# Post-layernorm attention and feed-forward block: loads of x from row 2 on and stores of the output issued by ACT in place of SP

## The chip, the cores and the metric

The kernel runs on one core of one Trainium2 chip. Its metric is device time in microseconds (us) of one execution. Five engines work side by side and are held together only by semaphores: TensorE (PE), VectorE (DVE), ScalarE (ACT), GpSimd (POOL) and SyncE (SP). SP computes nothing; in the kernel before it issues every DMA.

## The reference

For each of 16 batch rows, x is a 512 x 128 matrix of float32. The block is linear attention with 16 heads of 8 channels, a residual and a layer norm, then an RWKV feed-forward part, a residual and a second layer norm. Cut to what matters:

```python
phi_q, phi_k = elu(split_heads(x @ Wq.T)) + 1, elu(split_heads(x @ Wk.T)) + 1
vh = split_heads(x @ Wv.T)
kv, zk = einsum('bhncd,bhnce->bhnde', phi_k, vh), phi_k.sum(axis=3)
# S_prev, Z_prev: sums of kv and zk over the chunks before
A = tril(einsum('bhncd,bhnsd->bhncs', phi_q, phi_k))
y = (A @ vh + phi_q @ S_prev) / (A.sum(-1) + phi_q @ Z_prev + 1e-6)
x = layernorm(x + y @ Wp.T + bp)
xr, xk = mu_r * x + (1 - mu_r) * x_prev, mu_k * x + (1 - mu_k) * x_prev
x = layernorm(x + sigmoid(xr @ W_r.T) * (square(relu(xk @ W_k.T)) @ W_v.T))
```

## The kernel before, in words

One batch row is the unit of work. It sits in SBUF as 128 partitions by four tiles of 128 tokens; attention works in 16 chunks of 32 tokens. The 16 rows go through a software pipeline written out by hand: each engine has its own loop over i, and in step i it works on several rows at once, each in a later stage (n = i, i - 1, i - 2 and so on). Inside a step the order of the blocks is the order of the source, so an engine that waits for a semaphore holds up all that stands behind it in its step.

What a row n passes through, with the lines that the prediction uses:

- SP loads x[n] into one of two halves of `x_sb` (`load_x`, L154). Rows 0 and 1 are loaded ahead of the loop. From row 2 on the load stands near the end of SP's step i = n (L194 to L198); it waits until PE has transposed row n - 2 (`xT_ps`, PE L578) and POOL has made `xb` of row n - 2, which is x plus a bias (`xb_ready`, POOL L251). Both read the half that the load writes over.
- PE transposes x (L578), ACT copies it out as `xT` (L329), PE multiplies by the weights (L600, L646), ACT reads the query and key products out as `r_z` and `e_z` (L302, L303), and DVE makes `phiT` of them (L450). ACT copies the transposed keys out as `k_tok` (L359).
- SP moves data inside SBUF with three groups of four DMAs a row: `v_blocks` (L177), `state_bd` (L185, after POOL has summed the states) and `q_by_j` (L193, after `phiT`).
- PE computes scores (L495), DVE masks them into `A_sb` (L387), PE applies them (L504) and adds the part of earlier chunks from `state_bd` (L516); DVE divides (L425 to L430) and masks `kv` (L440), and POOL sums `kv` over chunks into `state` (L268, L272).
- ACT copies y out transposed as `yT` (L322), PE projects it (L589), DVE adds `xb` (L406) and takes statistics (L394, L397), POOL makes the scale and the shift (`deviations`, L232 to L237), and ACT normalizes into `x1` (`normalize`, L290, called at L340).
- The feed-forward part: PE transposes x1 (L636), ACT copies it out as `x1T` and scales it twice into `mu_x` (L367, L368, L297), DVE mixes (L418, L462), PE multiplies (L548, L609), ACT takes relu and tanh (L317, L354), POOL squares (`k_act`, L284), PE multiplies (L542), DVE makes `rk` (L457), POOL adds `z2` (L279), statistics and deviations follow as before, and ACT normalizes into one of two halves of `o_sb` (L290, called at L312).
- SP stores `o_sb` into the output (L203) in its step i = n + 8, as the last block of the step. It waits for `o_ready` of the row and for the store of the row before.

In POOL's step the second layer norm's deviations of row i - 6 come first, then `xb` of row i - 1, then the first layer norm's deviations of row i - 3, then the sums of states, `z2` and `k_act`. In ACT's step `k_tok` (row i - 1) is the last block but one; `x1T` and the first `mu_x` (row i - 4) are the last, and the next step begins with the second `mu_x`, `r_z`, `e_z`, `o_sb`, `k_relu`, `yT` and `xT`.

Of the kernel before, what the change touches and what calls it, by code (L numbers as in the profile page):

```python
# [10 lines left out]
def postln_block_kernel(nc, x, Wq, Wk, Wv, Wp, bp, W_r, W_k, W_v, mu_r, mu_k, out):  # L11
# [3 lines left out]
    B, T, E = x.shape  # L15
# [10 lines left out]
    DMA = 16  # L26
    assert E == 128 and H * D == E and T == TT * E and G * J == H

    with ExitStack() as ctx:
# [121 lines left out]
        @block.sync  # L151
        def _(sp):
            def load_x(n):
                sp.dma_start(x_sb[:, n % 2, :, :], x[n, :, :].rearrange("(t p) f -> p t f", p=E)).then_inc(x_in[n % 2], DMA)  # L154

            weights = tuple(enumerate((Wq, Wk, Wv, Wp, W_r, W_k, W_v)))
            load_x(0)
            for k, w in weights[:3]:
                sp.dma_start(w_in[:, k, :], w[:, :]).then_inc(qkv_loaded, DMA)
            for k, w in weights[3:]:  # L160
                sp.dma_start(w_in[:, k, :], w[:, :]).then_inc(w_loaded, DMA)
            sp.dma_start(bias_row[:, :], bp.rearrange("(a f) -> a f", a=1).broadcast_to([E, E])).then_inc(w_loaded, DMA)
            sp.dma_start(mu[:, 0:1], mu_r.rearrange("(f a) -> f a", a=1)).then_inc(w_loaded, DMA)
            sp.dma_start(mu[:, 1:2], mu_k.rearrange("(f a) -> f a", a=1)).then_inc(w_loaded, DMA)
            load_x(1)

            for i in range(B + 8):
                n = i - 2
                if live(n):
                    if n == 0:  # L170
                        sp.wait_ge(zeros_ready, 4)
                    sp.wait_ge(v_ready, n + 1)
                    wait(sp, av_ps, n - 1)
                    wait(sp, v_in, NB * DMA * n)
                    for b in range(NB):
                        rows = slice(C * b, C * b + C)
                        sp.dma_start(v_blocks[rows, n % 2, :, 1 + b, :], v_blocks[rows, n % 2, :, 0, :]).then_inc(v_in, DMA)  # L177
                n = i - 3
                if live(n):
                    sp.wait_ge(state_ready, ADDS * (n + 1))  # L180
                    wait(sp, av_ps, n - 1)
                    wait(sp, state_in, G * DMA * n)
                    for g in range(G):
                        rows = slice(C * g, C * g + C)
                        sp.dma_start(state_bd[rows, n % 2, g % 2, :, :].rearrange("p c n -> p (c n)"),  # L185
                                     state[rows, :, :, :].rearrange("p t b n -> p (t b n)")[:, GV:NCH * GV]).then_inc(state_in, DMA)
                n = i - 2
                if live(n):
                    sp.wait_ge(phi_ready, n + 1)
                    wait(sp, A_ps, n - 1)  # L190
                    wait(sp, q_in, J * DMA * n)
                    for j in range(J):
                        sp.dma_start(q_by_j[j::J, n % 2, j, :], phiT[j::J, n % 2, 0, :]).then_inc(q_in, DMA)  # L193
                n = i  # L194
                if live(n) and n > 1:
                    sp.wait_ge(xT_ps, n - 1)
                    sp.wait_ge(xb_ready, n - 1)
                    load_x(n)  # L198
                n = i - 8
                if live(n):  # L200
                    sp.wait_ge(o_ready, n + 1)
                    wait(sp, out_done, DMA * n)
                    sp.dma_start(out[n, :, :].rearrange("(t p) f -> p t f", p=E),  # L203
                                 o_sb[:, n % 2, :, :]).then_inc(out_done, DMA)
            sp.wait_ge(out_done, DMA * B)

        @block.gpsimd
# [79 lines left out]
        def _(act):  # L287
# [6 lines left out]
            for i in range(B + 7):  # L294
                n = i - 5
                if live(n):
                    nc.scalar.activation(mu_x[:, MU_R, :], pX1T, ACT.Copy, scale=mu[:, MU_R:MU_R + 1]).then_inc(mu_r_ready, 1)  # L297
                n = i - 1
                if live(n):
                    act.wait_ge(z_ps, n + 1)  # L300
                    wait(act, phi_ready, n - 1)
                    nc.scalar.activation(r_z[:, n % 2, :, :], pZ, ACT.Relu).then_inc(z_read, 1)  # L302
                    nc.scalar.activation(e_z[:, n % 2, :, :], pZ, ACT.Exp).then_inc(z_read, 1)  # L303
                if i == 1:
                    act.wait_ge(w_ps, 2)
                    nc.scalar.activation(wT[:, 3:6, :], pW2[:, 0:3 * E].rearrange("p (w f) -> p w f", w=3), ACT.Copy)
                    nc.scalar.activation(wT[:, 6, :], pW2[:, 3 * E:4 * E], ACT.Copy, scale=0.5).then_inc(w_ready, 1)
                n = i - 7
                if live(n):
                    act.wait_ge(shift2_ready, n + 1)  # L310
                    wait(act, out_done, DMA * (n - 1))
                    normalize(o_sb[:, n % 2, :, :], z2[:, n % 2, :, :], 1).then_inc(o_ready, 1)  # L312
                n = i - 5
                if live(n):
                    act.wait_ge(k_ps, n + 1)
                    wait(act, k_act_ready, n)
                    nc.scalar.activation(k_relu[:, :], pK, ACT.Relu).then_inc(relu_ready, 1)  # L317
                n = i - 3
                if live(n):
                    act.wait_ge(yT_ps, n + 1)  # L320
                    wait(act, wp_ps, n)
                    nc.scalar.activation(yT[:, :, :, :].rearrange("p t b q -> p b t q"),  # L322
                                         pYT.rearrange("p b (t q) -> p b t q", t=TT), ACT.Copy).then_inc(yT_ready, 1)
                n = i
                if live(n):
                    act.wait_ge(xT_ps, n + 1)
                    wait(act, z_ps, n - 1)
                    wait(act, v_ps, n - 1)
                    nc.scalar.activation(xT[:, n % 2, :], pXT, ACT.Copy).then_inc(xT_ready, 1)  # L329
                if i == 0:  # L330
                    act.wait_ge(w_ps, 1)
                    nc.scalar.activation(wT[:, WV, :], pW1[:, 2 * E:3 * E], ACT.Copy).then_inc(w_ready, 1)
                    nc.scalar.activation(wT[:, 0:2, :].rearrange("p w (g d j) -> p (w g) j d", g=G, d=D),
                                         pW1[:, 0:2 * E].rearrange("p (w j d) -> p w j d", w=2 * G, j=J), ACT.Copy).then_inc(w_ready, 1)
                n = i - 4
                if live(n):
                    act.wait_ge(shift1_ready, n + 1)
                    wait(act, z2_ready, n - 1)
                    wait(act, x1T_ps, n - 1)
                    normalize(x1[:, n % 2, :, :], z1[:, n % 2, :, :], 0).then_inc(x1_ready, 1)  # L340
                n = i
                if live(n):
                    act.wait_ge(v_ps, n + 1)
                    if n == 0:
                        act.wait_ge(ones_ready, 1)
                    wait(act, kv_ps, n - 1)
                    wait(act, v_in, NB * DMA * (n - 1))
                    nc.scalar.activation(v_blocks[:, n % 2, :, 0, :].rearrange("p t (h e) -> p t h e", e=V1)[:, :, :, 0:D],
                                         pV.rearrange("p t (h e) -> p t h e", e=D), ACT.Copy).then_inc(v_ready, 1)
                n = i - 5  # L350
                if live(n):
                    act.wait_ge(r_ps, n + 1)
                    wait(act, rk_ready, n)
                    nc.scalar.activation(th[:, :, :], pR, ACT.Tanh, scale=0.5).then_inc(th_ready, 1)  # L354
                n = i - 1
                if live(n):
                    act.wait_ge(kT_ps, n + 1)
                    wait(act, kv_ps, n)
                    nc.scalar.activation(k_tok[:, :, :], pKT, ACT.Copy).then_inc(k_tok_ready, 1)  # L359
                n = i - 4  # L360
                if live(n):
                    if n == 0:
                        act.wait_ge(w_loaded, 7 * DMA)
                    act.wait_ge(x1T_ps, n + 1)
                    wait(act, mix_k_ready, n)
                    wait(act, mix_r_ready, n)
                    nc.scalar.activation(x1T[:, 1:T + 1], pX1T, ACT.Copy)  # L367
                    nc.scalar.activation(mu_x[:, MU_K, :], pX1T, ACT.Copy, scale=mu[:, MU_K:MU_K + 1]).then_inc(x1T_ready, 1)  # L368
# [310 lines left out]
```

## Time and profile before

| what | us |
|---|---|
| median of 3 runs | 272.39 |
| lowest and highest of them | 270.01 and 272.84 |
| the profiled execution | 270.03 |
| its span, first to last instruction | 267.8 |
| PE busy | 236.6 |
| DVE, POOL, ACT busy | 179.2, 175.3, 166.0 |

The profile is one execution; 2.2 us of its 270.03 lie outside its span. Busy times are sums over a span in which the engines overlap. DMA issues are not counted as busy on the engine that makes them; in a timeline of SP they stand as SPq with the time that the issue held the queue of SP, and the transfer itself ends later.

### The profile page before, as it was taken

How to read it: one execution, taken by the hardware profiler on the slowest of the kernel's cores; microseconds unless marked ns; L12 is line 12 of the kernel's file. 1: busy time of each engine (PE TensorE's matmuls, PEld its weight loads, DVE VectorE, ACT ScalarE, POOL GpSimd, SP SyncE). 2: the span in 40 equal slices, each digit the busy share in tenths (PEclk: the TensorE clock that was granted, in tenths of full speed). 3: DMA queues.
4: the chain of work that ended last, by engine and by line, in shares of the span. 5: the costliest groups of instructions: out<-in, count | busy, mean ns of one | idle time of the engine just before them, and what ended most of it. 6: DMA issues, size and time to landing. Idle time of an engine off the chain costs nothing.

```text
span 267.8 us, 14860 instructions
## 1 busy us (share of the span) xinstructions
PE 236.6 (88%) x6439; PEld 175.5 (66%) x6439; DVE 179.2 (67%) x472; ACT 166.0 (62%) x309; POOL 175.3 (65%) x286
## 2 busy tenths in 40 slices
PE   3778798999999999999999999999999999966530
PEld 2456476767786767777777778586777777745320
DVE  6534465776677758686867777686868689887440
ACT  3452233848467684849585875868584848387842
POOL 7105254656486758777676867676878767868682
PEclk9999999999999999999999999999999999999985
DMA  4332424242323242423434242524242323230112
GB/s 114 87 102 48 133 66 117 74 102 84 88 76 94 57 122 62 134 61 94 107 89 121 81 133 63 143 53 137 57 141 60 105 47 87 64 101 2 39 40 78
DMA packets 33760, 23.20 MB, mean 87 GB/s; under 512 B 4000, under 2 KB 29600, under 8 KB 33696
## 3 DMA queue, kind: packets, MB, share of 16 engines
q1 hardware_dynamic: 33696, 22.27, 30.8%
q8 instruction: 50, 0.82, 1.3%
q14 instruction: 14, 0.11, 0.1%
HBM read 4.72 MB, written 4.19 MB: 33 GB/s over the span
## 4 chain that ended last, share of the span: by engine, by line
PE 69%; POOL 11%; DMA 5%; SPq 4%; issue 4%; DVE 3%; ACT 2%; POOLq 0%; ACTq 0%; DVEq 0%
PE banks L495 10%; PE banks L646 9%; PE banks L504 7%; PE banks L600 6%; PE banks L530 6%; PE banks L542 5%; PE banks L589 4%; PE banks L516 4%; PE banks L609 4%; PE banks L548 4%; SPq L185 3%; PE banks L578 3%; POOL rstd L235 3%; PE banks L564 3%; PE banks L624 3%
## 5 line engine op out<-in xcount | busy, mean ns | idle before, releaser
L268 POOL TENSOR_TENSOR state<-kv,state 128x36 f32<-128x36 f32 x48 | 26.9, 561 | 48.1 <-DVE kv L440 45.6
L387 DVE TENSOR_TENSOR A_sb<-banks,causal 128x512 f32<-128x512 f32 x64 | 39.8, 684 | 19.1 <-PE banks L495 19.1
L495 PE MATMUL banks<-q_by_j,phiT 32*32 32x128 f32 x2048 | 35.0, 279 | 4.3 <-DMA q_by_j<-phiT 2.9
L495 PEld LDWEIGHTS banks<-q_by_j,phiT 32*32 32x32 f32 x2048 | 23.5, 103 | 20.8 <-issue 18.2
L235 POOL TENSOR_TENSOR rstd<-var_eps,minus_half 128x4 f32<-128x4 f32 x32 | 34.7, 1086 | 2.7
L504 PEld LDWEIGHTS banks<-v_blocks,A_sb 128*32 128x32 f32 x2048 | 22.6, 109 | 17.4 <-issue 15.0
L290 ACT ACTIVATE x<-z,shift,rstd 128x128 f32<-128x128 f32 x64 | 26.3, 482 | 11.2 <-POOL z L279 10.0
L394 DVE BATCH_NORM_STATS2 stats<-z 128x6 f32<-128x128 f32 x128 | 27.8, 280 | 5.6 <-POOL z L279 5.0
L646 PE MATMUL banks<-xT,wT 128*128 128x512 f32 x64 | 31.4, 614 | 0.0
L418 DVE SCALAR_TENSOR_TENSOR mixed<-x1T,one_minus_mu,mu_x 128x512 f32<-128x512 f32 x16 | 12.8, 801 | 25.5 <-ACT mu_x L368 25.5
L504 PE MATMUL banks<-v_blocks,A_sb 128*32 128x36 f32 x2048 | 28.8, 200 | 1.2 <-issue 0.9
L272 POOL TENSOR_TENSOR state<-kv,state 128x144 f32<-128x144 f32 x48 | 27.2, 567 | 3.8
L290 ACT ACTIVATE o_sb<-z,shift,rstd 128x128 f32<-128x128 f32 x64 | 26.3, 489 | 5.3 <-POOL shift L237 5.3
L251 POOL TENSOR_TENSOR xb<-x_sb,bias_row 128x512 f32<-128x512 f32 x16 | 20.5, 1284 | 8.6 <-DVE z L406 6.3
L279 POOL TENSOR_TENSOR z<-rk,x 128x512 f32<-128x512 f32 x16 | 21.3, 1329 | 3.0 <-DVE rk L457 3.0
L322 ACT ACTIVATE yT<-banks 128x512 f32<-128x512 f32 x16 | 9.6, 597 | 20.5 <-PE banks L564 20.5
L600 PE MATMUL banks<-wT,xT 128*128 128x128 f32 x128 | 19.0, 294 | 3.4 <-ACT xT L329 3.1
L329 ACT ACTIVATE xT<-banks 128x512 f32<-128x512 f32 x16 | 9.6, 600 | 19.6 <-PE banks L578 19.6
L450 DVE SCALAR_TENSOR_TENSOR phiT<-e_z,r_z 128x1024 f32<-128x1024 f32 x16 | 19.5, 1216 | 2.7 <-ACT e_z L303 2.7
L302 ACT ACTIVATE r_z<-banks 128x1024 f32<-128x1024 f32 x16 | 16.4, 1026 | 6.7 <-PE banks L646 6.7
L600 PEld LDWEIGHTS banks<-wT,xT 128*128 128x128 f32 x128 | 16.3, 199 | 4.9 <-issue 3.5
L530 PE MATMUL banks<-v_blocks,k_tok 128*32 128x144 f32 x512 | 19.2, 289 | 0.1
(65 smaller groups left out, 468.2 us busy)
## 6 DMA issues: line engine op xcount, KB each, us to landing
v_blocks<-v_blocks SPq DMA_DIRECT2D x64, 72.0 KB
state_bd<-state SPq DMA_DIRECT2D x64, 67.5 KB
x_sb<-in_L_attn_x SPq DMA_DIRECT2D x16, 256.0 KB, 3.1
q_by_j<-phiT SPq DMA_DIRECT2D x64, 64.0 KB, 2.3
out<-o_sb SPq DMA_DIRECT2D x16, 256.0 KB, 3.1
w_in<-in_L_attn_Wq SPq DMA_DIRECT2D x1, 64.0 KB, 2.6
w_in<-in_L_attn_Wk SPq DMA_DIRECT2D x1, 64.0 KB, 2.4
w_in<-in_L_attn_Wv SPq DMA_DIRECT2D x1, 64.0 KB, 2.5
```

What stands on the lines that cost most here:

```text
L235: nc.gpsimd.tensor_tensor(rstd[:, k, :], var_eps[:, k, :], minus_half[:, :], ALU.pow).then_inc(rstd_ready, 1)
L268: nc.gpsimd.tensor_tensor(state[:, t, 0, :], kv[:, t - 1, 0, :], state[:, t - 1, 0, :], ALU.add).then_inc(state_ready, 1)
L272: nc.gpsimd.tensor_tensor(state[:, :, b, :], kv[:, :, b, :], state[:, :, b - 1, :], ALU.add).then_inc(state_ready, 1)
L279: nc.gpsimd.tensor_tensor(z2[:, n % 2, :, :], rk[:, :, :], x1[:, n % 2, :, :], ALU.add).then_inc(z2_ready, 1)
L290: last = nc.scalar.activation(dst[:, t, :], src[:, t, :], ACT.Identity, bias=shift[:, k, t:t + 1], scale=rstd[:, k, t:t + 1])
L387: nc.vector.tensor_tensor(A_sb[:, n % 2, g, :, :, :].rearrange("p t j q -> p (t j) q"), pA[:, g, :].rearrange("p (a q) -> p a q", q=C), ca ...
L394: nc.vector.bn_stats(stats[:, k, t, :], src[:, t, :]).then_inc(stats_ready, 1)
L495: last = mm(pA[C * b:C * b + C, g, J * C * t:J * C * t + J * C], phiT[rows, n % 2, 1, tok:tok + C], q_by_j[rows, n % 2, :, tok:tok + C], s ...
L504: mm(pAV[C * t:C * t + C, g // 2, :, g % 2, V1 * j:V1 * j + V1], A_sb[:, n % 2, g, t, j, :], v_blocks[:, n % 2, t, 1:1 + NB, V1 * h:V1 * h ...
L530: last = mm(pKV[C * g:C * g + C, t // 2, t % 2, :, :], k_tok[:, t, C * g:C * g + C], v_blocks[:, n % 2, t, 0:NB, GV * g:GV * g + GV], star ...
L600: last = mm(pV[:, t, :], xT[:, n % 2, E * t:E * t + E], wT[:, WV, :], start=True, stop=True)
L646: last = mm(pZ[:, w, :], wT[:, w, :], xT[:, n % 2, :], start=True, stop=True)
```

## The change

The load of row n, for n from 2 on, goes from SP's step i = n to ACT's step i = n - 1, behind `k_tok` and ahead of `x1T`, with the same two waits. The store of a row goes from SP's step i = n + 8 to ACT's step i = n + 7, right behind the `normalize` that makes the row, with the same two waits. SP's loop ends five steps earlier, since it has nothing left to do there; its last wait for all stores stays. The loads of rows 0 and 1, of the weights, and the twelve DMAs a row inside SBUF stay on SP.

```diff
-            for i in range(B + 8):
+            for i in range(B + 3):
...
-                n = i
-                if live(n) and n > 1:
-                    sp.wait_ge(xT_ps, n - 1)
-                    sp.wait_ge(xb_ready, n - 1)
-                    load_x(n)
-                n = i - 8
-                if live(n):
-                    sp.wait_ge(o_ready, n + 1)
-                    wait(sp, out_done, DMA * n)
-                    sp.dma_start(out[n, :, :].rearrange("(t p) f -> p t f", p=E),
-                                 o_sb[:, n % 2, :, :]).then_inc(out_done, DMA)
             sp.wait_ge(out_done, DMA * B)
...
                     normalize(o_sb[:, n % 2, :, :], z2[:, n % 2, :, :], 1).then_inc(o_ready, 1)
+                    act.wait_ge(o_ready, n + 1)
+                    wait(act, out_done, DMA * n)
+                    nc.scalar.dma_start(out[n, :, :].rearrange("(t p) f -> p t f", p=E),
+                                        o_sb[:, n % 2, :, :]).then_inc(out_done, DMA)
...
                     nc.scalar.activation(k_tok[:, :, :], pKT, ACT.Copy).then_inc(k_tok_ready, 1)
+                n = i + 1
+                if 2 <= n < B:
+
+                    act.wait_ge(xT_ps, n - 1)
+                    act.wait_ge(xb_ready, n - 1)
+                    nc.scalar.dma_start(x_sb[:, n % 2, :, :], x[n, :, :].rearrange("(t p) f -> p t f", p=E)).then_inc(x_in[n % 2], DMA)
                 n = i - 4
```

## Rows read from the trace of the kernel before

**Rows 1.** The page: the chain that ended last, and DMA queue 1.

```profile
PE 69%; POOL 11%; DMA 5%; SPq 4%; issue 4%; DVE 3%; ACT 2%; POOLq 0%; ACTq 0%; DVEq 0%
...
q1 hardware_dynamic: 33696, 22.27, 30.8%
```

**Rows 2.** Busy time in two stretches: length, then PE, PEld, DVE, ACT, POOL; PEclk.

```profile
56.60:219.00 162.40, 161.11 (x4547) 120.09 (x4553) 117.50 (x313) 111.54 (x207) 116.73 (x187) 1.00 0.35 93
219.00:267.80 48.80, 30.37 (x707) 23.28 (x688) 29.97 (x103) 29.42 (x65) 34.68 (x56) 0.91 0.20 57
```

**Rows 3.** PE's timeline, one period: start, duration, line, operation, count.

```profile
123.71 1.88 PE L646 MATMUL banks<-xT,wT 128*128 128x512 f32 x4
...
137.94 1.88 PE L646 MATMUL banks<-xT,wT 128*128 128x512 f32 x4
...
144.02 1.07 PE L495 MATMUL banks<-q_by_j,phiT 32*32 32x128 f32 x64
...
147.09 1.06 PE L589 MATMUL banks<-wT,yT 128*128 128x128 f32 x8
```

**Rows 4.** SP's queue: waits from 72 to 220 us (total, times, longest).

```profile
SPq L185 <- POOL state L272: 33.7, 11, 3.4
...
SPq L197 <- POOL xb L251: 6.4, 8, 1.5
```

**Rows 5.** ACT's timeline in that period (in brackets: idle before, releaser).

```profile
137.15 0.60 ACT L359 ACTIVATE k_tok<-banks 128x512 f32<-128x512 f32 x1 [0.23 <-PE banks L624]
138.15 0.60 ACT L367 ACTIVATE x1T<-banks 128x512 f32<-128x512 f32 x1 [0.40 <-PE banks L636]
...
140.78 1.02 ACT L303 ACTIVATE e_z<-banks 128x1024 f32<-128x1024 f32 x1
141.69 1.64 ACT L290 ACTIVATE o_sb<-z,shift,rstd 128x128 f32<-128x128 f32 x4
144.12 0.60 ACT L317 ACTIVATE k_relu<-banks 128x512 f32<-128x512 f32 x1 [0.80 <-PE banks L548]
145.71 0.60 ACT L322 ACTIVATE yT<-banks 128x512 f32<-128x512 f32 x1 [0.99 <-PE banks L564]
```

**Rows 6.** POOL's timeline in that period.

```profile
138.00 1.28 POOL L251 TENSOR_TENSOR xb<-x_sb,bias_row 128x512 f32<-128x512 f32 x1
...
143.34 1.85 POOL L268 TENSOR_TENSOR state<-kv,state 128x36 f32<-128x36 f32 x3 [1.75 <-DVE kv L440]
...
147.19 1.28 POOL L279 TENSOR_TENSOR z<-rk,x 128x512 f32<-128x512 f32 x1
```

**Rows 7.** SP's queue in that period: the load.

```profile
139.35 0.38 SPq L154 DMA_DIRECT2D x_sb<-in_L_attn_x  x1
```

**Rows 8.** DMA issues by line: duration in ns, min/median/max: loads, q_by_j.

```profile
L154 SPq DMA_DIRECT2D x_sb<-in_L_attn_x x16: 376/439/1209, 0.8 to 197.6; - x16
...
L193 SPq DMA_DIRECT2D q_by_j<-phiT x64: 526/594/1719, 14.2 to 225.1; - x64
```

**Rows 9.** DVE's timeline in that period.

```profile
141.06 0.23 DVE L425 TENSOR_SCALAR den<-banks 128x64 f32<-128x64 f32 x1 [0.95 <-PE banks L516]
...
149.11 0.86 DVE L394 BATCH_NORM_STATS2 stats<-z 128x6 f32<-128x128 f32 x4
```

**Rows 10.** The drain: ACT's and POOL's timeline.

```profile
254.81 0.60 ACT L317 ACTIVATE k_relu<-banks 128x512 f32<-128x512 f32 x1
...
255.88 1.04 POOL L284 TENSOR_TENSOR k_act<-k_relu 128x512 f32<-128x512 f32 x1
```

**Rows 11.** The start: ACT, SP's queue and PE.

```profile
25.18 0.60 ACT L359 ACTIVATE k_tok<-banks 128x512 f32<-128x512 f32 x1 [0.68 <-PE banks L624]
...
50.94 2.44 SPq L193 DMA_DIRECT2D q_by_j<-phiT  x4
...
31.77 1.06 PE L495 MATMUL banks<-q_by_j,phiT 32*32 32x128 f32 x64 [1.61 <-DMA q_by_j<-phiT]
...
56.63 1.07 PE L495 MATMUL banks<-q_by_j,phiT 32*32 32x128 f32 x64 [0.31 <-DMA q_by_j<-phiT]
```

## The prediction

> **What bounds the kernel now.** I read the chain of waits first. PE holds 69% of it, POOL 11%, the queue of SP 4% and ACT 2% [rows 1]. Busy time by stretch shows where: between 56.6 and 219 us PE works 161.11 of 162.40 us at full clock, while ACT has 111.54 [rows 2]. So in two thirds of the run PE is the bound, with a period from one row's L646 to the next of 137.94 - 123.71 = 14.23 us [rows 3], and nothing taken from SP can shorten it. Ahead of that stretch the pipeline fills and PE waits for q_by_j; behind it, it drains and POOL and DVE decide.
>
> Next I read who SP waits for. In the middle it stands 33.7 us over 11 rows at L185 until POOL has the states, and at the load itself 6.4 us over 8 rows until POOL has xb [rows 4]. Both matter. The first says that time saved on SP is spent again at L185. The second says that the load does not wait for its place on SP, it waits for xb, and it will do so on ACT too.
>
> **The change, part by part.** Off SP go 14 loads and 16 stores of about 0.44 us each [rows 8]. What follows them in the loop is v_blocks, then the wait of L185; that wait hides the whole saving. Value: 0.
>
> *The load on ACT, rows 7 to 15.* k_tok ends at 137.15 + 0.60 = 137.75, and x1T begins at 138.15 [rows 5]. xb ends only at 138.00 + 1.28 = 139.28 [rows 6]. ACT stands in order, so x1T and all behind it in ACT now wait for xb and the issue. SP's load began at 139.35, 0.07 after xb, and took 0.38 [rows 7]. With another 0.07 to the next instruction, x1T begins near 139.80 in place of 138.15: ACT is 1.65 us late in each of these nine rows. The waits of SP for xb are eight, the ninth being hidden behind q_by_j.
>
> Who waits behind it? Four paths, each with its cover:
>
> - e_z would end at 140.78 + 1.02 + 1.65 = 143.45. PE's scores need it and begin at 144.02 [rows 3, 5]. 0.57 us is left, so PE does not wait yet.
> - DVE's mix of L418 begins 1.65 later, but DVE sat idle 0.95 us right behind it [rows 9]; den, y, kv move by 0.70.
> - kv releases POOL's states at 143.34, and POOL works without a gap from there to z2, which ends at 147.19 + 1.28 = 148.47 [rows 6]. It now ends near 149.17. DVE's second statistics began at 149.11 [rows 9], so they move by about 0.1, and with them the deviations and the next xb.
> - o_sb ends 1.65 late, near 141.69 + 1.64 + 1.65 = 144.98. Its store has to wait for o_ready (0.07), is issued (0.38) and lets go (0.07): k_relu runs from 145.50. yT, before at 145.71, starts near 146.0 and ends near 146.6 [rows 5]. PE's L589 begins at 147.09 [rows 3], and 0.5 us is left.
>
> The third path closes a ring: xb, load, x1T, mu_x, mix, kv, states, z2, statistics, deviations, next xb. Its length is the old period plus about 0.1 us with an issue of 0.38. Nine turns make 0.9, of which PE's cover of 0.57 takes most: 0.3 us. With the median issue of 0.44 [rows 8] it is 9 x 0.16 - 0.57 = 0.9 us. I take 0.6, between the two. ACT's own issue is not in this trace, and this is the unknown that counts. From below: an issue that held ACT for nothing would leave the ring 0.28 short of the period and cost 0. From above: the longest load issue, 1.209 us [rows 8], in every row gives 9 x (0.10 + 0.83) - 0.57 = 7.8 us. The load is the nearest row to itself, hence 0.38 to 0.44. No gain can come from this part, because the ring only grows.
>
> *The loads of rows 2 to 6 on ACT* stand where xb is early. After k_tok of 25.18 + 0.60 = 25.78 [rows 11] ACT still has idle time, and the load of row 3 is issued some 3.5 us earlier than from SP. PE did not wait for x there, so nothing is gained by that. But the load now runs beside q_by_j instead of behind it, and PE waits for q_by_j at 31.77 (1.61) and at 56.63 (0.31) [rows 11]. A packet of queue 1 costs 0.308 x 16 x 267.8 / 33696 = 0.039 us of one engine [rows 1]; a load of 512 rows of 512 bytes has 32 on each of 16 engines, 1.25 us. The worst is a last q_by_j that lands 1.25 us later at the last of these waits, the best is that the 0.31 goes. I take 0, since the parts of q_by_j are issued over 2.44 us and the load should have drained before the last.
>
> Here a rule weighs against the change. The Trainium skill, Perfetto Trace Analysis, section DMA Instruction — HWDGE (DVE, Sync), says that an issue first locks a descriptor generator which sequencers share, and that this lock wait is inside the time that the profile gives the issue. By it the load of row 5, issued near 51.1 while SP issues q_by_j from 50.94 to 53.38 [rows 11], would hold up q_by_j by its 0.44 us, and the sum would be 0.44 higher. By the rows alone, in which only one queue ever issues, the two would go side by side at no price; no run so far shows which.
>
> *The stores on ACT.* In the middle they lie in the 0.80 us ahead of k_relu, as counted in the fourth path. In the drain ACT has no such gap everywhere: k_relu at 254.81 follows o_sb with no idle [rows 10]. A store ahead of it (0.07 + 0.38 + 0.07 = 0.52) ends k_relu at 255.93 in place of 255.41, and k_act, on the chain, began at 255.88 [rows 10]: 0.1 us late, from there to the end. In the other drain steps POOL's z2 ends later than the delayed k_relu. The last store goes out as soon as it did. Value: 0.1. If the issue took 1.209 it would be 0.9; from below 0.
>
> Sum: 0 (SP) + 0.6 (ring) + 0 (start) + 0.1 (drain) = 0.7 us. On the profiled execution that is 270.03 + 0.7 = 270.7. That execution lies at the low end of the runs shown (270.01 to 272.84); against their median of 272.39 the forecast is 273.1.
>
> **The rivals.**
>
> *ACT becomes the bound.* The same ring, with a longer issue. For it: its cover is used up at 0.38 us, PE's slack is 0.57 once, and SP's own issues of q_by_j take 0.594 in the median, some loads up to 1.209 [rows 8]. Against it: the loads that SP issued after a wait for xb took 0.38. Each 0.1 us more costs 0.9 us. It is over 1% (2.7 us) when issue and the return to ACTIVATE exceed what I counted by about 0.24 us, that is an issue of 0.62. With 0.9: 9 x 0.62 - 0.57 = 5.0, and 0.4 in the drain: 277.8.
>
> *A relieved SP feeds PE sooner.* If the loads and stores are what makes q_by_j late, PE's two waits of 1.61 and 0.31 go [rows 11], and a third like them: at most 2.9 us, 269.5. Against it: ahead of q_by_j stands L185, which waits for POOL and not for SP. That wait remains.
>
> *The load in the way of q_by_j at the start.* Without the order of one queue, 1.25 us at one wait, 2.5 at two. For it: the loads of rows 3 to 5 move right beside q_by_j. Against: L185 and L193 take 5 us to issue, a load 1.25 to drain. With 1.25 and the 0.7: 274.3.
>
> That the change doesn't do what it says is true of half of it: from row 7 on the load waits for xb on either queue and starts no earlier. This is inside the forecast.
>
> **How the numbers follow.** Forecast, PE stays the bound and ACT's delay just fits: 0.50. ACT the bound: 0.32, most of it over 1%. Load against q_by_j: 0.12. Relieved SP: 0.06. About 1% is what a measurement of this kernel can tell from no change. Slower by over 1%: 0.30 of the ring's 0.32 and 0.02 of the start, 0.32. Faster by over 1%: 0.06. The rest, 0.62, is within it. The range goes from 270.0, where the sum is nothing and the runs fall low as the profiled one did, to 278.0, an issue of 0.9 on ACT. The likeliest case's own range is 271.5 to 275.
>
> **What would show it.** Right: ACT idle ahead of the load near 1.5 us in rows 7 to 15, released by POOL L251; DVE's wait at L418 longer by 1.65; PE's scores with no wait for e_z; L646 still 14.2 to 14.3 apart. Wrong: PE waits at L495 for ACT L303, or a period above 14.5, then the issue is longer than counted; or PE's waits for q_by_j at the start gone or doubled.

## The result, and the profile after

The change makes the kernel slower by about 1%. Over 20 runs of each on one chip the median went from 271.69 to 273.13 us; the ratio is 1.0107, with a 95% interval of 1.0075 to 1.0139, some 2.9 us. The ratio is that of the runs within 1.5% of the fastest of their kernel (10 of 20 before, 15 of 20 after); over all runs the medians stand 1.44 us, or 0.5%, apart. On a second chip (run e7_changed below) it was 1.0092 (1.0050 to 1.0134). The forecast had 0.7 us, and "slower by over 1%" at 0.32.

In the changed kernel PE's lines stand one lower (L646 is L645, L495 is L494, L589 is L588); on ACT k_tok is L352, x1T L366, e_z L292, k_relu L310, yT L315, the load L358 and the store L304; xb on POOL is L240.

First the page, for [rows 1]: the chain, and the queues, of which there are now two.

```profile
PE 72%; POOL 9%; issue 5%; DVE 4%; DMA 4%; SPq 3%; ACT 2%; POOLq 0%; DVEq 0%
...
q1 hardware_dynamic: 17856, 14.40, 20.5%
q10 hardware_dynamic: 15840, 7.87, 9.8%
```

PE is still the chain, with a larger share; ACT has not become it. Then ACT's timeline over one period, for [rows 5] (start, duration, line, operation; idle before and releaser in brackets; ACTq is a DMA issue):

```profile
139.66 0.58 ACT L352 ACTIVATE k_tok<-banks 128x512 f32<-128x512 f32 x1
141.58 0.37 ACTq L358 DMA_DIRECT2D x_sb<-in_L_attn_x  x1
142.07 0.60 ACT L366 ACTIVATE x1T<-banks 128x512 f32<-128x512 f32 x1 [1.84 <-POOL xb L240]
...
144.61 1.04 ACT L292 ACTIVATE e_z<-banks 128x1024 f32<-128x1024 f32 x1
145.52 1.66 ACT L279 ACTIVATE o_sb<-z,shift,rstd 128x128 f32<-128x128 f32 x4
147.21 0.39 ACTq L304 DMA_DIRECT2D out<-o_sb  x1
147.70 0.60 ACT L310 ACTIVATE k_relu<-banks 128x512 f32<-128x512 f32 x1 [0.52 <-ACT o_sb L279]
148.20 0.59 ACT L315 ACTIVATE yT<-banks 128x512 f32<-128x512 f32 x1
```

ACT is done with k_tok at 140.24, stands until POOL has xb, issues for 0.37 and starts x1T 0.12 later. The store follows o_sb and puts 0.52 ahead of k_relu. The same period on PE, for [rows 3]:

```profile
125.84 1.88 PE L645 MATMUL banks<-xT,wT 128*128 128x512 f32 x4
...
140.10 1.88 PE L645 MATMUL banks<-xT,wT 128*128 128x512 f32 x4
...
146.17 1.07 PE L494 MATMUL banks<-q_by_j,phiT 32*32 32x128 f32 x64
...
149.25 1.24 PE L588 MATMUL banks<-wT,yT 128*128 128x128 f32 x8
```

The period here is 140.10 - 125.84 = 14.26, against 14.23. e_z ends at 145.65 and PE begins the scores at 146.17. So in this period PE loses next to nothing, as forecast. The loss is elsewhere. L646 of row 5 began at 64.79 before and begins at 66.62 now: 1.83 us are lost in the fill. Row 15 went from 210.65 to 213.85, another 1.37 in ten periods, and the end from 267.8 to 271.7.

In the fill, the lines of ACT's queue, SP's queue and PE around row 2's scores are these, and below them SP's queue and PE in the kernel before:

```profile
39.25 0.37 ACTq L358 DMA_DIRECT2D x_sb<-in_L_attn_x  x1
...
39.41 2.44 SPq L193 DMA_DIRECT2D q_by_j<-phiT  x4
...
45.62 1.06 PE L494 MATMUL banks<-q_by_j,phiT 32*32 32x128 f32 x64 [2.60 <-DMA q_by_j<-phiT]
```

```profile
37.63 3.20 SPq L193 DMA_DIRECT2D q_by_j<-phiT  x4
...
43.81 1.06 PE L495 MATMUL banks<-q_by_j,phiT 32*32 32x128 f32 x64 [0.99 <-DMA q_by_j<-phiT]
```

The load of row 4 goes out just ahead of row 2's q_by_j, in a queue of its own, and PE waits 2.60 us for q_by_j; in the profile before it waited 0.99 there. But q_by_j itself went out 1.78 us later (39.41 against 37.63), and from its issue to the scores it took 6.21 us, against 6.18 before. So the load beside it did not hold it up here; q_by_j was late already when it was issued.

In the middle, the periods that are long are long at one kind of place: a gap inside a run of equal matmuls, that waits for nothing which the profile shows ("issue"). Step 12 of PE's loop (where row 10 is at its scores) has one 48 matmuls into the second half of the scores. First the kernel before, then the changed one, at the same instruction:

```profile
160.93 0.45 PE L495 MATMUL banks<-q_by_j,phiT 32*32 32x128 f32 x16 [0.18 <-issue]
```

```profile
163.91 0.45 PE L494 MATMUL banks<-q_by_j,phiT 32*32 32x128 f32 x16 [0.92 <-issue]
```

The gap was 0.18 and is 0.92. One profile does not tell a cause from chance here, and the experiments had to.

### The profile page after: what moved, and what is told of

Same layout as the page of the kernel before. It is cut to its first block, busy times and chain, and to the rows that moved or that the text cites. A ratio compares the mean times of both kernels' runs of the same rounds, so it can differ in the third digit from the quotient of the medians.

```text
span 271.7 us, 14860 instructions
## 1 busy us (share of the span) xinstructions
PE 237.0 (87%) x6439; PEld 175.6 (65%) x6439; DVE 178.8 (66%) x472; ACT 164.2 (60%) x309; POOL 172.2 (63%) x286
## 4 chain that ended last, share of the span: by engine, by line
PE 72%; POOL 9%; issue 5%; DVE 4%; DMA 4%; SPq 3%; ACT 2%; POOLq 0%; DVEq 0%
PE banks L494 11%; PE banks L645 9%; PE banks L503 8%; PE banks L529 6%; PE banks L599 6%; PE banks L541 5%; PE banks L547 4%; PE banks L515 4%; PE banks L588 4%; PE banks L608 4%; PE banks L563 3%; PE banks L577 3%; PE banks L623 3%; PE banks L635 3%; POOL rstd L224 2%
## 5 line engine op out<-in xcount | busy, mean ns | idle before, releaser
L494 PE MATMUL banks<-q_by_j,phiT 32*32 32x128 f32 x2048 | 35.5, 279 | 6.1 <-DMA q_by_j<-phiT 4.4
L494 PEld LDWEIGHTS banks<-q_by_j,phiT 32*32 32x32 f32 x2048 | 23.3, 103 | 23.2 <-issue 16.0
L224 POOL TENSOR_TENSOR rstd<-var_eps,minus_half 128x4 f32<-128x4 f32 x32 | 33.7, 1052 | 2.7
L645 PE MATMUL banks<-xT,wT 128*128 128x512 f32 x64 | 31.5, 616 | 0.0
L240 POOL TENSOR_TENSOR xb<-x_sb,bias_row 128x512 f32<-128x512 f32 x16 | 20.4, 1278 | 9.6 <-DVE z L405 7.1
L366 ACT ACTIVATE x1T<-banks 128x512 f32<-128x512 f32 x16 | 9.6, 601 | 20.5 <-POOL xb L240 18.1
L541 PE MATMUL banks<-wT,k_act 128*128 128x128 f32 x128 | 18.3, 286 | 1.1 <-POOL k_act L273 1.1
```

The source lines that it names most:

```text
L224: nc.gpsimd.tensor_tensor(rstd[:, k, :], var_eps[:, k, :], minus_half[:, :], ALU.pow).then_inc(rstd_ready, 1)
L494: last = mm(pA[C * b:C * b + C, g, J * C * t:J * C * t + J * C], phiT[rows, n % 2, 1, tok:tok + C], q_by_j[rows, n % 2, :, tok:tok + C], s ...
L541: last = mm(pF[:, t, :], k_act[:, E * t:E * t + E], wT[:, WFV, :], start=True, stop=True)
L645: last = mm(pZ[:, w, :], wT[:, w, :], xT[:, n % 2, :], start=True, stop=True)
```

## The experiments

All ratios are against the kernel before on the same chip. "Ten periods" is the time from L646 of row 5 to that of row 15 in the run's profile.

| run | loads 2 to 6 | ACT stands ahead of x1T, rows 7 to 15 | ratio (95% interval) | L646 of row 5, of row 15 | ten periods |
|---|---|---|---|---|---|
| before | SP | no | 1 | 64.79, 210.65 | 145.86 |
| changed | ACT | yes | 1.0107 (1.0075 to 1.0139) | 66.62, 213.85 | 147.23 |
| e1_loads | ACT | yes | 1.0165 (1.0114 to 1.0216) | 65.01, 213.15 | 148.14 |
| e2_stores | SP | no | 1.0003 (0.9969 to 1.0037) | 64.47, 209.20 | 144.73 |
| e3_loads_first | ACT | no | 1.0030 (0.9997 to 1.0064) | 65.14, 211.18 | 146.04 |
| e4_loads_late | SP | yes | 1.0102 (1.0068 to 1.0135) | 64.45, 213.65 | 149.20 |
| e5_behind_ez | SP | no | 1.0010 (0.9974 to 1.0046) | 64.50, 209.22 | 144.72 |
| e6_wait_alone | SP | yes | 1.0131 (1.0068 to 1.0193) | 63.94, 211.26 | 147.32 |
| e7_changed | ACT | yes | 1.0092 (1.0050 to 1.0134) | 64.88, 212.74 | 147.86 |
| e8_q_first | SP | no | 1.0012 (0.9968 to 1.0055) | 64.61, 210.26 | 145.65 |
| e9_pe_waits | SP | no, PE waits instead | 1.0119 (1.0056 to 1.0182) | 64.34, 213.26 | 148.92 |
| e10_mended | SP | no | 1.0019 (0.9978 to 1.0060) | 65.02, 208.87 | 143.85 |
| e11_before | SP | no | one run of the kernel before | 67.02, 212.34 | 145.32 |

**Which part costs.** Four kernels take the change apart: all loads, the stores, the first loads, the late loads.

e1_loads: the changed kernel's load block on ACT, SP's store as before.

```diff
-                if live(n) and n > 1:          # SP: load_x(n)
+                if 2 <= n < B:                 # ACT, behind k_tok: the load of row n = i + 1
```

> Only the loads of rows 2 to 15 on ACT, the stores still on SP. If the loads at the start are the cost (the load of row 4 in the way of q_by_j, PE's wait at the scores of row 2 up from 0.99 to about 2.6 us), this has nearly the whole loss: 2 to 3 us over the kernel before, and L646 of row 4 about 1.9 later than before. If the stores on ACT are the cost, within 0.7 us of the kernel before. If the ring through xb is the cost, the period of L646 in rows 8 to 15 is 0.1 us or more above 14.23.

1.65% slower: it has the whole loss, if not more, and the guess that it lies in the fill has not held. L646 of row 4 came at 51.36, 0.3 later than before, PE did not wait for q_by_j in the fill at all, and of the 3.8 us that the span of its profile is longer, 2.3 lie in the ten periods.

e2_stores: only the stores on ACT.

```diff
+                    act.wait_ge(o_ready, n + 1)
+                    wait(act, out_done, DMA * n)
+                    nc.scalar.dma_start(out[n, :, :].rearrange("(t p) f -> p t f", p=E),
+                                        o_sb[:, n % 2, :, :]).then_inc(out_done, DMA)
```

> Only the stores on ACT, the loads still on SP. If the loads at the start are the cost: 0 to 0.5 us over the kernel before, PE's waits for q_by_j as in the kernel before (2.9 us in all). If the stores are the cost (k_relu late in the drain, PE's own gaps longer where a store is under way): 1.5 us or more over it, in the rows from 6 on.

No difference: 1.0003, to within 0.4%. The stores cost nothing that shows.

e3_loads_first and e4_loads_late: the load block on ACT for rows 2 to 6 alone, and for rows 7 to 15 alone; SP keeps the others.

```diff
+                if 2 <= n < 7:                 # e3
+                if 7 <= n < B:                 # e4
```

> Loads of rows 2 to 6 on ACT, all else on SP. If the loads at the start are the cost: 1.5 to 2.5 us over the kernel before, q_by_j landing over 4 us once and PE's waits for q_by_j 4 us or more in all, and from row 6 on the old period. If the ring or the stores are the cost: no difference from the kernel before, and PE's waits for q_by_j near 2.9 us in all.

> Loads of rows 7 to 15 on ACT, all else on SP. ACT waits some 1.8 us ahead of x1T in nine rows. If my reckoning of the ring holds, the cover of 0.57 us takes most of it: 0 to 0.9 us over the kernel before, period 14.23 to 14.35. If the ring is the cost: 2 us or more over it, with a period above 14.45.

The first loads cost 0.3%, an interval that touches 1: a part of the loss at most. The late loads cost 1.02%, some 2.7 us, where 0 to 0.9 had been reckoned. The mean period is 14.92, above the 14.45 of the other expectation, but it is 14.59 in the kernel before too; and rows 8, 11 and 14 of e4 take 14.22, 14.23 and 14.22, where a ring that had grown too long would lengthen every turn. The loss sits in single rows. PE's waits between 60 and 222 us in e4 (total, times, longest), against 1.0 us in all before ("issue" is time in which PE waits for nothing that the page shows):

```profile
PE banks L501 <- issue: 3.5, 7, 0.9
PE banks L510 <- issue: 0.6, 3, 0.2
```

L501 is the scores, L510 the application of the scores. PE waits for no other engine at all in this stretch.

**Where the load runs, or that ACT stands.** e5_behind_ez keeps the late loads on ACT, but behind e_z of the next step; e6_wait_alone keeps all loads on SP, and ACT waits at the old place and issues 2 KB to a tile that nobody reads (the work is that of the kernel before, and this beside it).

```diff
+                n = i                          # e5: behind e_z
+                if 7 <= n < B:
+                    act.wait_ge(xT_ps, n - 1)
+                    act.wait_ge(xb_ready, n - 1)
+                    nc.scalar.dma_start(x_sb[:, n % 2, :, :], x[n, :, :].rearrange("(t p) f -> p t f", p=E)).then_inc(x_in[n % 2], DMA)
```

```diff
+                n = i + 1                      # e6: behind k_tok
+                if 7 <= n < B:
+                    act.wait_ge(xT_ps, n - 1)
+                    act.wait_ge(xb_ready, n - 1)
+                    wait(act, probe_in, DMA * (n - 7))
+                    nc.scalar.dma_start(probe[:, :], x[0, 0:E, 0:4]).then_inc(probe_in, DMA)
```

> Loads of rows 7 to 15 on ACT, but behind e_z of the next step, where xb is long there; all else on SP. If the loss comes of ACT standing still ahead of x1T (so that e_z reaches PE just in time): within 0.3% of the kernel before, ACT's wait for xb gone, PE's own gaps at the scores between 58 and 222 us back to 1 to 2 us. If it comes of a second DMA queue beside the one of SP: still 0.7% or more slower, PE's gaps 3 us or more.

> All loads and stores on SP as before; ACT, in the nine rows, only waits for xb and issues a DMA of 2 KB into a tile that nobody reads. If the loss comes of ACT standing still ahead of x1T: 0.7 to 1.3% slower, as with the late loads on ACT. If it comes of where the load's data runs: within 0.3% of the kernel before.

The two come out on opposite sides. The loads on ACT without the standing: 1.0010. The standing without the loads: 1.0131. ACT's timeline in e5 shows the load with no wait in its way, and x1T waiting 0.39 us for PE again, as in [rows 5]:

```profile
138.16 0.60 ACT L372 ACTIVATE x1T<-banks 128x512 f32<-128x512 f32 x1 [0.39 <-PE banks L641]
...
139.88 1.03 ACT L302 ACTIVATE r_z<-banks 128x1024 f32<-128x1024 f32 x1
139.95 0.37 ACTq L308 DMA_DIRECT2D x_sb<-in_L_attn_x  x1
140.81 1.02 ACT L303 ACTIVATE e_z<-banks 128x1024 f32<-128x1024 f32 x1
```

In e6 x1T is as late as in the changed kernel, and e_z with it:

```profile
140.07 0.60 ACT L375 ACTIVATE x1T<-banks 128x512 f32<-128x512 f32 x1 [1.88 <-issue]
...
142.60 1.04 ACT L305 ACTIVATE e_z<-banks 128x1024 f32<-128x1024 f32 x1
```

So in these nine rows the queue, the engine that issues and the moment of the transfer cost nothing that shows. That ACT stands does.

**The changed kernel again, and the fill.**

> The changed kernel again, beside the others on one chip. 0.7 to 1.5% slower than the kernel before by either theory; its profile shows whether PE's gaps at the scores (2.4 us between 58 and 222 us in the first profile, against 1.0 before) are longer again.

0.92% slower, and PE's gaps in the ten periods were 3.0 us. e8_q_first puts q_by_j ahead of state_bd on SP for rows 1 to 4 of the kernel before:

```diff
+                n = i - 2                      # ahead of the block of state_bd
+                if live(n) and n < 5:
+                    sp.wait_ge(phi_ready, n + 1)
+                    wait(sp, A_ps, n - 1)
+                    wait(sp, q_in, J * DMA * n)
+                    for j in range(J):
+                        sp.dma_start(q_by_j[j::J, n % 2, j, :], phiT[j::J, n % 2, 0, :]).then_inc(q_in, DMA)
```

> The kernel before with q_by_j ahead of state_bd on SP for rows 1 to 4. If PE's waits for q_by_j at the start (2.9 us in all) are on the path: 1 to 2.5 us faster, those waits gone, up to 1 us of new wait for state_bd. If the fill is bound by the states anyway: no difference.

No difference: 1.0012 (0.9968 to 1.0055). In its profile PE no longer waits for q_by_j, and between 24 and 60 us it has gaps of its own in their place (1.6 us), and some wait for state_bd (0.7):

```profile
PE banks L502 <- issue: 1.6, 4, 0.6
PE banks L523 <- DMA state_bd<-state: 0.7, 2, 0.4
```

**Why a late e_z costs PE, that does not wait for it.** PE's queue is the part of PE that reads its instructions in order, waits for semaphores and hands matmuls to the array, and it can be ahead of what the array works on. Before, e_z ended at 140.78 + 1.02 = 141.80 and the scores began at 144.02 [rows 3, 5], 2.2 us later. In the changed kernel e_z ends 0.5 us ahead of them. But the scores need DVE's y as well, and the trace has a record of the wait of PE's queue for it, at L555 (L554 in the changed kernel). Here it is with y, first before, while the array was still at L542, then changed (of the wait: duration in ns, three times the same, and start):

```profile
L555 PEldq EVENT_SEMAPHORE  x1: 1032/1032/1032, 141.6 to 141.6; - x1
141.91 0.69 DVE L430 TENSOR_TENSOR y<-banks,rden 128x512 f32<-128x512 f32 x1
```

```profile
143.29 0.77 DVE L417 SCALAR_TENSOR_TENSOR mixed<-x1T,one_minus_mu,mu_x 128x512 f32<-128x512 f32 x1 [3.27 <-ACT mu_x L367]
...
L554 PEldq EVENT_SEMAPHORE  x1: 1326/1326/1326, 144.2 to 144.2; - x1
144.81 0.69 DVE L429 TENSOR_TENSOR y<-banks,rden 128x512 f32<-128x512 f32 x1
```

Before, y held the queue until 142.64, and it went on 1.4 us ahead of the scores, not 2.2. In the changed kernel y holds it until 145.55 and e_z until 145.65, 0.5 us ahead. Both come late because ACT stands: e_z directly, y because DVE's mix ahead of it waits for mu_x, which ACT makes right behind x1T. If PE's gaps are covered by how far its queue runs ahead, any wait that its queue passes late must cost the same, with ACT as before. e9_pe_waits adds to the kernel before one wait of PE for its own products:

```diff
                     pe.wait_ge(q_in, J * DMA * (n + 1))
+                    wait(pe, f_ps, n - 3)
                     scores(n, (0, 1))
```

> The kernel before with one wait more on PE: ahead of the scores it waits until its own products of L542, of the same step, have landed. They land about 0.8 us before the scores begin, so the wait itself costs nothing; but PE's queue cannot run ahead through it, as it cannot when e_z comes late. ACT, DVE, POOL and the DMAs are as before. If the loss of the late loads is PE's queue losing its run-ahead: 0.4 to 1.2% slower, PE's gaps at the scores longer, ten periods from row 5 to 15 over 146.5 us. If it is late data on the path through DVE and POOL: no difference from the kernel before.

1.19% slower, ten periods of 148.92, with the programs of ACT, DVE, POOL and SP untouched. PE's queue now passes its last wait 0.7 us ahead of the scores (144.60 and 145.29 in step 11). The wait itself is free, as PE's L647 (the old L646) of rows 13 to 15 shows, with periods of 14.23 and 14.22:

```profile
184.81 1.88 PE L647 MATMUL banks<-xT,wT 128*128 128x512 f32 x4
199.04 1.88 PE L647 MATMUL banks<-xT,wT 128*128 128x512 f32 x4
213.26 1.88 PE L647 MATMUL banks<-xT,wT 128*128 128x512 f32 x4
```

What it costs stands in the gaps. PE's timeline of steps 12 and 13, both in the second half of the scores, where step 13 had no gap in the profile before:

```profile
162.94 0.47 PE L495 MATMUL banks<-q_by_j,phiT 32*32 32x128 f32 x20 [0.60 <-issue]
...
178.37 0.89 PE L495 MATMUL banks<-q_by_j,phiT 32*32 32x128 f32 x44 [0.68 <-issue]
```

Over all profiles the ten periods separate without overlap: 143.85 to 146.04 where PE's queue was free to run ahead, 147.23 to 149.20 where it was not. The means are 145.2 (before, e2, e3, e5, e8, e10, e11) and 148.1 (changed, e1, e4, e6, e7, e9).

What the gaps wait for stands in the traces too, in the packets of the queue that brings PE its program. In step 12 of the kernel before, PE's queue passes the wait for y at 156.85 and a packet of 16 KB starts at 158.07, 0.16 us ahead of the first of the scores; the gap is 0.18. In the changed kernel the queue passes at 159.85 and the packet starts at 160.94, 0.46 behind the first of the scores; the gap is 0.92. In e9 it is 159.15 and 160.14, 0.29 behind, and a gap of 0.60. So it is at this place in all profiles. Where the queue passes 1.3 to 1.4 us ahead of the scores (the seven profiles first named), the packet starts between 0.38 ahead of them and 0.17 behind, in e11 alone 0.82 behind, and the gap is 0.51 at most; where it passes 0.35 to 0.82 ahead (the six others), the packet starts 0.29 to 1.01 behind and the gap is 0.42 to 1.19. A queue that passes late has its next instructions brought late, and the array waits for them. Why the packet was late in e11 is not shown. The last section shows that every gap is of this kind, and that they are all of the difference.

**Mended.** e10_mended is the changed kernel with e5's place for the late loads, the first loads on SP, the stores on ACT.

> The changed kernel with the loads of rows 7 to 15 behind e_z on ACT and those of rows 2 to 6 back on SP; stores on ACT. If the two parts found (ACT standing still, the first loads beside q_by_j) are all of the loss: within 0.35% of the kernel before. If the stores cost something together with the loads: 0.5% or more slower.

1.0019 (0.9978 to 1.0060): what is left of the loss cannot be told from nothing. PE has one gap of 0.2 us left in the ten periods. It is no faster than the kernel before by what can be measured, so no version was found that beats the kernel before.

> The kernel before once more, for a second profile. If PE's gaps are set by what the other engines do, the ten periods from row 5 to row 15 take 144.5 to 146.1 us, as in the runs whose ACT did not stand still; if they are chance from run to run, anything up to 149 us can come.

The second profile of the kernel before gave ten periods of 212.34 - 67.02 = 145.32, inside the expected band. In that execution, of 270.99 us, row 1 came late (L646 at 17.47 against 15.51): so much the fill alone can vary.

## Why the prediction was right, and where it failed

The sign and the range held, and most of the timeline came out to within 0.2 us. The size did not: 2.9 us where 0.7 was summed. That the median of 273.13 falls on the forecast of 273.1 is luck: the forecast stood on 272.39, the median of three runs of the kernel before, and that of twenty is 271.69.

- *SP's saving is worth nothing.* Held: SP now waits 56.9 us in all at L185, against 48.4 over the same 16 rows before, and e2 and e5, which also free SP, gain nothing.
- *The load waits for xb on ACT; x1T 1.65 us late.* Held: 18.1 us of idle ahead of x1T in nine rows, 1.84 in the one shown, which puts e_z 0.52 us ahead of the scores where 0.57 was reckoned. y is 0.74 us late against L646 of its period, where 0.70 was reckoned. The issue took 0.374 us in the median (14 loads), shorter than the 0.44 feared:

```profile
L358 ACTq DMA_DIRECT2D x_sb<-in_L_attn_x x14: 374/374/435, 16.0 to 201.1; - x14
```

- *e_z: "0.57 us is left, so PE does not wait yet."* This is the step that failed. PE indeed waits for no data. But the prediction took the cover as free to spend. It was holding something: how far PE's queue runs ahead of the array, and with it how early PE's next instructions are brought. What came of that are longer gaps at the places where PE waits for its program. The prediction also missed that the scores need y, which it moved by 0.70 and followed to POOL alone; the queue's lead was 1.4 us, not 2.2, and 0.5 was left of it. The ring was sized at 0.6 us; ACT's standing measured 2.7 us (e4).
- *The ring xb to xb, longer by 0.1 a turn.* Not seen as a cost: periods of 14.22 and 14.23 stand among the late rows of e4 and e7. The place was right, the mechanism of the price was not. The rival "ACT becomes the bound" has the right place and a wrong mechanism as well: the issue was short, and a period above 14.5 throughout did not come.
- *The fill, taken as 0 with 1.25 as the upper bound.* It seems to cost more than 0, and how stays open. From L646 of row 1 to that of row 5 the four profiles with the first loads on ACT take 50.1 to 50.9 us, the nine with them on SP 48.6 to 49.6. But in three of the four row 1 came early (14.07 to 15.03, against 15.37 to 17.47 on SP), so that at row 5 the two groups overlap, and in time e3 gives 0.3%, an interval that starts just under 1. The rival of the load in the way of q_by_j is not borne out: PE's waits for q_by_j up to 60 us rose from 2.9 to 4.4 us in the first profile, where q_by_j was issued late, but are 0 in e1, 0.2 in e7 and 2.2 in e3, where PE waits for state_bd, y and e_z too.
- *The lock rule that the prediction cites from the Trainium skill (Perfetto Trace Analysis, section DMA Instruction — HWDGE (DVE, Sync)).* By it the issues of both queues would be longer where they meet. The trace shows no sign of it: the load at 39.25 took 0.37, the four of q_by_j that began at 39.41 took 2.44, as elsewhere, and the eight issues of q_by_j that meet one of ACT in the changed kernel have the same median as the others, 594 ns.
- *The stores: 0.1 us in the drain.* e2 measures 0, within its 0.35%.
- *"Wrong" signs.* The prediction named PE waiting for e_z, a period above 14.5, or waits for q_by_j doubled. The first profile showed only the last, from 0.99 to 2.60 at one place; e7, the same kernel, shows those waits gone but for 0.2 us, and a single wait of 1.0 us for e_z, in the fill. So these signs say little of the loss in the ten periods. That gaps of PE itself might grow was not on the list, though the profile before had them.

## What to carry to other kernels

A wait added to an engine in the middle of its order is paid by all that stands behind it, so a DMA goes to a place where what it waits for is long there: behind e_z the same load costs nothing. Slack read as "the consumer starts 2.2 us after its input is ready" is not all free, if the consumer is an engine whose queue has to run ahead through that wait. Before spending it, see which input of the consumer comes last (here y, with 1.4 us), look for gaps of that engine that wait for nothing, and expect them to grow.

## What the runs showed of the hardware that was not expected

PE's gaps stand at fixed numbers in its instruction stream. In the second half of the scores of step 12 the gap comes after 48 of 64 matmuls in the kernel before, in its second profile, and in the changed kernel, e1, e3, e4, e6 and e7, 0.18 to 1.19 us long; in step 13 it comes after 24 wherever there is one. In e9 it comes after 44 and after 20. There PE has executed seven and eight waits more by then, and a matmul with its weight load is two instructions. Counted from PE's first instruction in the trace, all 68 gaps in the ten periods of the thirteen profiles stand at number 192 or 193 of a block of 256.

They are PE waiting for its program. The page of the kernel before lists a queue of kind "instruction":

```profile
q8 instruction: 50, 0.82, 1.3%
```

Its packets hold 16,384 bytes each, and with the one behind the span there are 51, for 13,056 instructions that the trace counts on PE: one packet for 256. Every one of the 68 gaps ends 1.23 to 1.66 us after such a packet has ended. Between 64 and 214 us PE passes that place 423 times, and never sooner than 1.20 us after the packet; where it has no gap, the packet lies 2.2 us back in the median. And this is all of the difference between the ten periods: of their 4020 matmuls the 330 around that place (numbers 176 to 196 of a block) took 11.6 to 14.4 us in the seven profiles in which PE's queue was free and 15.3 to 17.5 in the six others, the 3690 others 131.5 to 132.2 in all thirteen. What sets the 1.2 us between the end of the packet and PE's next matmul no run here shows.

An issue on ACT does not stop the ACTIVATE ahead of it: in e5 the load was issued from 139.95, while r_z was still at work and e_z followed at 140.81 without a gap. Behind a wait it has a price beside the wait: in the changed kernel the load held ACT for 0.37 us and x1T began 0.12 after it, and the store put 0.52 ahead of k_relu.
